# Attention scores from three row bands of the matrix array, weighing in two column halves, in-degrees counted in the convolution, and other sort boundaries

**Profiler page.** One profiled execution on the slowest core, in us unless ns is written; L12 is line 12 of the kernel. 1 busy time (PEld: TensorE's weight loads), 2 busy tenths in 40 slices (PEclk: granted clock), 3 DMA queues, 4 the chain that ended last, 5 costly groups with the idle time before them and its releaser, 6 DMA issues. The chain is left out here.

```text
span 4548.0 us, 60959 instructions
## 1 busy us (share of the span) xinstructions
PE 3210.2 (71%) x12548; PEld 1728.2 (38%) x12599; DVE 2204.8 (48%) x5702; ACT 805.6 (18%) x2034; POOL 2638.1 (58%) x2752
## 2 busy tenths in 40 slices
PE   1077767899999577777777777999555555655557
PEld 0022222355555222222222224666444444444444
DVE  7799999533333566666666663221222222222221
ACT  2011111243443111111111110000111111111111
POOL 0077774366620677777777775600367767776661
PEclk9599999888888899999999998999555555555555
DMA  6010010011100100010000000000122221122221
GB/s 263 1 23 22 23 23 15 14 24 24 24 8 0 18 17 17 17 18 17 17 17 17 17 17 19 23 0 0 26 36 37 37 36 37 38 36 35 36 35 13
DMA packets 280660, 124.86 MB, mean 27 GB/s; under 512 B 210494, under 2 KB 264254, under 8 KB 278462
## 3 DMA queue, kind: packets, MB, share of 16 engines
q0 software_dynamic: 80800, 56.75, 7.6%
q1 hardware_dynamic: 199838, 67.84, 6.4%
HBM read 82.08 MB, written 42.31 MB: 27 GB/s over the span
## 5 line engine op out<-in xcount | busy, mean ns | idle before, releaser
L899 PE MATMUL conv_ps_agg<-room 128*128 128x512 f32 x1722 | 922.8, 651 | 294.9 <-PEq L75 288.3
L854 POOL DMA_INDIRECT conv_feat<-features,conv_src x861 | 954.7, 1109 | 286.1 <-issue 252.3
L1244 POOL DMA_INDIRECT edge_half<-half_rows,edge_idx x880 | 854.4, 971 | 365.7 <-issue 262.5
L882 DVE TENSOR_TENSOR room<-conv_feat,conv_sh 128x512 f32<-128x512 f32 x861 | 597.3, 694 | 328.1 <-DVEq L75 246.9
L537 PE MATMUL adja_ps<-adja_hot_key,adja_hot_low 128*128 128x512 bf16 (+1 forms) x1950 | 440.2, 345 | 292.6 <-PEq L75 262.0
L899 PEld LDWEIGHTS conv_ps_agg<-room 128*128 128x128 f32 x1722 | 297.5, 200 | 900.3 <-issue 899.1
L1323 PE MATMUL edge_ps_s<-edge_hid,edge_hot 128*128 128x64 f32 x1760 | 415.5, 418 | 271.9 <-PEq L75 271.9
L1323 PEld LDWEIGHTS edge_ps_s<-edge_hid,edge_hot 128*128 128x128 f32 x1760 | 406.4, 330 | 367.2 <-issue 352.0
L527 DVE TENSOR_SCALAR adja_hot_key<-room 128x800 bf16<-128x800 int16 x1000 | 490.6, 491 | 0.0
L1279 DVE TENSOR_TENSOR edge_pre<-edge_ps_h,edge_half 128x256 f32<-128x256 f32 x220 | 93.1, 423 | 773.2 <-DMA edge_half<-half_rows,edge_idx 659.0
L484 POOL DMA_INDIRECT sorted_edges<-adja_pay,adja_place x352 | 354.2, 1006 | 157.8 <-issue 84.2
(11 more groups left out here) (278 smaller groups left out, 3197.1 us busy)
## 6 DMA issues: line engine op xcount, KB each, us to landing
sorted_edges<-setu_blank SPq DMA_DIRECT2D x16, 1258.0 KB, 21.3
edge_pay<-sorted_edges SPq DMA_DIRECT2D x222, 68.0 KB, 2.0
edge_half<-half_rows,edge_idx POOLq DMA_INDIRECT x880
conv_feat<-features,conv_src POOLq DMA_INDIRECT x861, 2.4
harmonics<-setu_sh SPq DMA_DIRECT2D x1, 6272.0 KB, 16.7
adja_pay<-pay_in SPq DMA_DIRECT2D x88, 68.0 KB
sorted_edges<-adja_pay,adja_place POOLq DMA_INDIRECT x352
atte_pay<-pay_in SPq DMA_DIRECT2D x76, 68.0 KB
```

The source lines that it names most:

```text
L854: pool.indirect_dma_start(feat[:, j, :], None, a.h, bass.IndirectOffsetOnAxis(src[:, j:j + 1], 0)).then_inc(s_feat[j], 16)
L882: v.tensor_tensor(msg[:, k, :].rearrange("p (i k) -> p i k", k=NSH), feat[:, j, :].unsqueeze(2).to_broadcast([P, D, NSH]), sh[:, j, :].uns ...
L899: nc.tensor.matmul(ps_agg[:, :], hot[:, j, :], msg[:, j, :], start=first, stop=True, skip_group_check=True).then_inc(s_edge_free, 1)
L1244: pool.indirect_dma_start(half[:, q, j, :], None, a.half, bass.IndirectOffsetOnAxis(idx[:, q, j:j + 1], 0)).then_inc(s_half[q], 16)
```

**Timings so far.**

| what | us |
|---|---|
| time, median of 3 runs | 4542.98 (4526.1 to 4551.56) |
| the profiled execution's own time | 4549.95 |
| its span in the trace | 4548.0 |
| TensorE busy, whole span | 3210.2 |
| attention stretch, 844 to 1476 | 632.0, TensorE busy 593.38, VectorE 243.09, ScalarE 255.62 |
| convolution and the norm behind it, 1500 to 2745 | 1245.0, TensorE busy 960.95, GpSimd 954.93 |

**Task.**

```python
h = relu(layernorm(x)); n = h / max(norm(h), 1e-12)
e = beta * sum(n[src] * n[dst], -1)                   # layer 0: attention
p = exp(e - segment_max(e, dst)[dst])
x = x + segment_sum(h[src] * (p / segment_sum(p, dst)[dst])[:, None], dst)
h = relu(layernorm(x))                                # layer 1: convolution
x = x + segment_sum(h[src][:, :, None] * Y(edge_attr_3)[:, None, :], dst).reshape(N, -1) @ W + b
h = relu(layernorm(x)); f = h                         # layer 2: ten steps
for _ in range(10):
    f = segment_sum((f * outdeg ** -0.5)[src], dst) * indeg[:, None] ** -0.5 * 0.9 + 0.1 * h
x = x + f                                             # layer 3, an edge MLP, follows
```

**Change tried.**

- The normalised features are copied into three more bands of 32 partitions at the start of the adjacency phase, the query is written to all four bands, and the scores of three chunks are issued together, each from its own band of rows into its own PSUM bank.
- The weighing of even and odd node blocks goes to output columns 0 and 64, and the final transposition becomes a matmul with a matrix that adds the two halves.
- The one-column matmuls that counted in-degrees leave the attention and stand in the convolution, once per block.
- The first two parts of the sort end at group 104 and 148 instead of 88 and 164.

```diff
-SORT_A, SORT_B = 88, 164
+SORT_A, SORT_B = 104, 148
...
+            for i in range(1, P // D):
+                sp.dma_start(m.wide[i * D:(i + 1) * D, :], m.nT).then_inc(s_bands, 16)
+            sp.wait_ge(s_bands, 16 * (P // D - 1))
...
+        BANDS, ODD = 3, 64
-        q = sb("query", [D, P], F32)
+        q = sb("query", [P, P], F32)
-        oT = sb("oT", [D + 1, P], F32)
-        ps_s = [ctx.enter_context(nc.psum_tensor(f"atte_ps_s{i}", [P, BANK], F32)) for i in range(2)]
+        oT = sb("oT", [ODD + D + 1, P], F32)
+        fold = sb("fold", [ODD + D + 1, D + 1], F32)
+        ps_s = [ctx.enter_context(nc.psum_tensor(f"atte_ps_s{i}", [P, BANK], F32)) for i in range(BANDS)]
-        ps_d = ctx.enter_context(nc.psum_tensor("atte_ps_d", [P, BANK], F32))
-        s_step, s_deg_free, s_oT, s_oT_copied = sem("s_step"), sem("s_deg_free"), sem("s_oT"), sem("s_oT_copied")
+        s_step, s_oT, s_oT_copied = sem("s_step"), sem("s_oT"), sem("s_oT_copied")
...
-            def score(n, b):
+            def score(n0):
+                group = range(n0, min(n0 + BANDS, NC))
+                for i, n in enumerate(group):
+                    c, w = CHUNKS[n]
+                    last = nc.tensor.matmul(ps_s[i][:, 0:w], q[i * D:(i + 1) * D, :], m.wide[i * D:(i + 1) * D, c:c + w],
+                                            start=True, stop=True)
+                last.then_inc(s_s, len(group))
+            def counts(n, b):
+                for i in range(w // P):
+                    last = nc.tensor.matmul(ps_a[n % 2][:, i * P:(i + 1) * P], m.adjT[:, c // P + i, bass.ds(b * P, P)],
+                                            m.identb[:, :], start=True, stop=True)
+                last.then_inc(s_a, 1)
+            def ahead(n, b):
+                    take(pe, s_scored, 2)
+                    counts(0, b)
-                    take(pe, s_deg_free)
-                take(pe, s_scored)
-                nc.tensor.matmul(ps_s[n % 2][:, 0:w], q[:, :], m.nT[:, c:c + w], start=True, stop=True).then_inc(s_s, 1)
-                for i in range(w // P):
-                    h = c // P + i
-                    counts = m.adjT[:, h, bass.ds(b * P, P)]
-                    nc.tensor.matmul(ps_d[:, 0:1], counts, m.onesb[:, 0:1], start=h == 0, stop=h == NB - 1)
-                    last = nc.tensor.matmul(ps_a[n % 2][:, i * P:(i + 1) * P], counts, m.identb[:, :], start=True, stop=True)
-                last.then_inc(s_a, 1)
+                    score(0)
+                elif n == 1:
+                    counts(1, b)
+                elif n == 2:
+                    take(pe, s_scored)
+                    counts(2, b)
+                elif n == 3:
+                    take(pe, s_scored)
+                    counts(3, b)
+                    take(pe, s_scored)
+                    score(3)
+                elif n == 4:
+                    counts(4, b)
+                elif n == 5:
+                    take(pe, s_scored)
+                    counts(5, b)
+                    score(6)
+                else:
+                    take(pe, s_scored)
+                    counts(6, b)
...
-                    last = nc.tensor.matmul(ps_o[0:D + 1, 0:P], m.hw[:, h, :], pT[:, n % 2, i * P:(i + 1) * P],
-                                            start=h == 0, stop=h == NB - 1)
+                    at = ODD * (h % 2)
+                    last = nc.tensor.matmul(ps_o[at:at + D + 1, 0:P], m.hw[:, h, :], pT[:, n % 2, i * P:(i + 1) * P],
+                                            start=h < 2, stop=h >= NB - 2)
-                    nc.tensor.transpose(ps_o[:, P:P + D + 1], oT[:, :], m.ident[0:D + 1, 0:D + 1]).then_inc(s_o, 1)
+                    nc.tensor.matmul(ps_o[:, P:P + D + 1], oT[:, :], fold[:, :], start=True, stop=True).then_inc(s_o, 1)
-                score(n, 0)
+                ahead(n, 0)
-                    score(n, b + 1)
+                    ahead(n, b + 1)
...
-                nc.scalar.activation(q[:, :], m.nT[:, bass.ds(b * P, P)], ACT.Copy, scale=m.beta[:, 0:1]).then_inc(s_q, 1)
+                nc.scalar.activation(q[:, :], m.wide[:, bass.ds(b * P, P)], ACT.Copy, scale=m.beta[:, 0:1]).then_inc(s_q, 1)
-                if n == NC - 1:
-                    nc.scalar.activation(m.indeg[:, bass.ds(b, 1)], ps_d[:, 0:1], ACT.Copy).then_inc(s_deg_free, 1)
-            act.sem_inc(s_deg_free, 1)
-                v.tensor_tensor_reduce(out=sc[:, c:c + w], in0=ps_s[n % 2][:, 0:w], in1=pen[:, n % 2, 0:w],
+                v.tensor_tensor_reduce(out=sc[:, c:c + w], in0=ps_s[n % BANDS][:, 0:w], in1=pen[:, n % 2, 0:w],
...
-                v.tensor_copy(oT[:, :], ps_o[0:D + 1, 0:P]).then_inc(s_oT_copied, 1)
+                v.tensor_copy(oT[:, :], ps_o[0:ODD + D + 1, 0:P]).then_inc(s_oT_copied, 1)
+            run(v.memset(ps_o[:, 0:P], 0.0))
+            run(v.memset(fold[:, :], 0.0))
+            for at in (0, ODD):
+                run(v.tensor_copy(fold[at:at + D + 1, :], m.ident[at:at + D + 1, at:at + D + 1]))
...
+            def incoming(b):
+                take(pe, s_deg_free)
+                for h in range(NB):
+                    last = nc.tensor.matmul(ps_d[:, :], m.adjT[:, h, bass.ds(b * P, P)], m.onesb[:, 0:1],
+                                            start=h == 0, stop=h == NB - 1)
+                last.then_inc(s_deg, 1)
...
             pe.wait_ge(s_w, 32)
             pe.sem_inc(s_edge_free, AHEAD)
+            pe.sem_inc(s_deg_free, 1)
             lo, hi = bounds(pe, 0)
+            incoming(0)
             first_round()
             other_rounds(lo, hi)
             with pe.Fori(1, NB) as b:
                 lo, hi = bounds(pe, b)
                 first_round()
                 weights()
+                incoming(b)
                 other_rounds(lo, hi)
             weights()
...
+            def received(b):
+                take(act, s_deg)
+                nc.scalar.activation(m.indeg[:, bass.ds(b, 1)], ps_d[:, 0:1], ACT.Copy).then_inc(s_deg_free, 1)
...
                 outgoing(b, 0)
                 sources(lo + UN)
                 weighted(b - 1)
+                received(b)
                 other_sources(b, lo, hi)
             sums()
             weighted(NB - 1)
```

More of the change, by code:

```diff
@@ L200, in _ @@
             sp.dma_start(m.x[:, :, :], a.x.rearrange("(h p) c -> p h c", p=P)).then_inc(s_x, 16)
-            sp.dma_start(m.beta[:, :], a.beta.rearrange("(a b) -> a b", a=1).to_broadcast([D, 1])).then_inc(s_w, 16)
+            sp.dma_start(m.beta[:, :], a.beta.rearrange("(a b) -> a b", a=1).to_broadcast([P, 1])).then_inc(s_w, 16)
             sp.dma_start(srcp[:, :], a.src.rearrange("(p t) -> p t", p=P)).then_inc(s_srcp, 16)
@@ L505, in adjacency_phase @@
         s_read = [sem(f"s_read{i}") for i in range(2)]
+        s_bands = sem("s_bands")
         def bounds(eng, w):
@@ L817, in convolution_phase @@
         ps_o = ctx.enter_context(nc.psum_tensor("conv_ps_o", [P, D], F32))
+        ps_d = ctx.enter_context(nc.psum_tensor("conv_ps_d", [P, 1], F32))
         s_w, s_lane, s_src, s_feat_free = sem("s_w"), sem("s_lane"), sem("s_src"), sem("s_feat_free")
@@ L824, in convolution_phase @@
         s_agg, s_t, s_aggT, s_o, s_done = sem("s_agg"), sem("s_t"), sem("s_aggT"), sem("s_o"), sem("s_done")
-        s_junk = sem("s_junk")
+        s_junk, s_deg, s_deg_free = sem("s_junk"), sem("s_deg"), sem("s_deg_free")
         def bounds(eng, b):
@@ L969, in _ @@
             sources(lo + UN)
+            received(0)
             other_sources(0, lo, hi)
@@ L1482, in program @@
         m.x = sb("x", [P, NB, D], F32)
-        m.beta = sb("beta", [D, 1], F32)
+        m.beta = sb("beta", [P, 1], F32)
         m.ends = sb("ends", [P, T, 2], I16)
```

**Outcome.** Run time went down by 3.1%.

| | before | after |
|---|---|---|
| time, median (lowest to highest), 4 runs each | 4545.77 (4526.1 to 4551.56) | 4390.44 (4388.02 to 4435.48) |
| ratio after to before | | 0.9685, 95% interval 0.9653 to 0.9718 |
| adjacency phase, to the first query | 844.3 | 868.8 |
| attention, first query to last result | 633.5 | 374.9 |
| convolution, first gather to last sum | 1245.9 | 1332.6 |

The kernel is 3.2% faster. The span fell by 158 us: attention gave 259 us, the adjacency phase took 24 us of it back, the convolution 87 us; the rest of the phases together gave some 10 us. The times of phases come from one profiled execution of each kernel.

What follows compares the result with a forecast made beforehand. TensorE was taken to bound attention, busy 593 of 632 us. Saving 100 us over 25 blocks, less some 20 us for the sort and 5 us for counts, gave 75 us less: 4467 us, range 4370 to 4570.

Steps and rivals of the forecast that it cites:

- its net of 75 us less: Whole kernel: 100 us saved in attention, against some 20 us for the sort and 5 us for counts, giving 4467 us.
- a bound of one third to two thirds on the score time: Attention scores: strictly ordered passes save one third, full overlap of three bands two thirds; 2.2 to 4.4 us per block.
- the 2.3 to 3.1 us that the forecast allowed: Attention weighing: the column halves take 2.3 to 3.1 us off each block of 6.25 chunks.
- I count on about 4: Attention: of 5 to 8 us possible per block of 25 us, about 4 are saved, 100 us over 25 blocks.
- a TensorE with shorter work has more gaps and is likelier to sit at the half clock: Attention: one reason, beside block handoffs and VectorE and ScalarE nearing the limit, for counting on only about 4 us.
- The forecast's rival: Attention: overlap comes but clock stays half; attention 690 us, kernel about 4620; chance of slower by over 0.5%: 0.14.
- the counts in the convolution run in TensorE's slack; I allow 5 us: Convolution: in-degree counting moved there fits in TensorE's idle time and costs 5 us.
- The sort: Adjacency phase: 64 more scatters and the band copies push the scatters' end to 862 us; phase ends some 20 us later.
- the new deal: Sort's new boundaries: 64 more scatters in the adjacency phase, counted in the some 20 us set against the gain.

**Why the prediction had the direction right and two of its terms wrong.**

The forecast was 4467 us, within 4370 to 4570; the measured 4390.44 us lies inside, near the lower end. That is luck in part: its net of 75 us less hides two large errors of opposite sign, 159 us too little saved in attention and 82 us too little lost in the convolution. Had the convolution lost only 5 us, the kernel would have come to some 4308 us, outside the range.

**The main cause, right in kind.** The kernel became faster because TensorE, which bound attention, runs matmuls of different row bands and of different column halves side by side. The forecast held that no row showed such overlap and put a bound of one third to two thirds on the score time. It was close to the upper bound: three chunks of scores take 1.13 us from three bands, where one chunk had held TensorE for 1.06 us and three take 2.81 us when all read one band. The Trainium skill, TensorEngine Tiling (Array Packing), section Key Properties, says that different tiles can execute weight loads and matmuls in parallel; these 1.13 us against 2.81 us agree. With all scores put back on one band attention took 550 us in place of 375; with only the weighing put back in one column group, 418 us. Eight weighing matmuls go from 1.06 to 0.63 us, 2.7 us per block, inside the 2.3 to 3.1 us that the forecast allowed.

**The step that failed first: of 5 to 8 us that the matmuls of a block would save, "I count on about 4", 100 us in all.** Measured are 10.3 us per block (633.5 / 25 = 25.3 to 374.9 / 25 = 15.0, the first and last blocks included), 259 us. The reason given, that a TensorE with shorter work has more gaps and is likelier to sit at the half clock, came out the other way: the mean clock of attention went from 0.81 to 0.95, at a busy share that fell from 94% to 85%. In the kernel before, TensorE runs at half the clock for a stretch behind all 24 block ends that have a block behind them; after the change behind 6 of 24; with all scores put back on one band behind 23 of 24.

At the full clock the bands save 2.81 - 1.13 = 1.68 us per group, two groups per block, 84 us over 25 blocks; with neither bands nor halves attention took 585 us at 0.81, and with the bands alone 418 us at 0.95, 167 us less. The other half, 83 us, goes with the clock. An estimate from the two means agrees: 0.81 means 38% of 585 us at half the clock and 0.95 means 10% of 418 us, and the time lost to it is half of each stretch, 111 and 21 us, a difference of 90. No run changed the clock alone, and why it stays up with the bands is open: at the same busy share of 90% it was 0.95 with the bands and 0.77 without. Another 48 us were gone already with neither bands nor halves; scores in groups of three and the counts that left attention account for some 38 of them by an estimate from the rows. The forecast's rival, a half clock throughout with a time near 4620 us, did not come about in attention in any of these kernels whose bands were in use.

**The step that failed second: "the counts in the convolution run in TensorE's slack; I allow 5 us".** The convolution grew by 87 us. The mean slack of TensorE in that phase is real (busy 963 of 1246 us before), but the 25 matmuls of a block stand in one burst of 2.7 us at its boundary, behind the weight matmuls of the block before. At the boundary near 1760 us the message slots fill, VectorE stands for 3.75 us, and GpSimd, whose gathers set the pace, for 3.20 us; over the phase the waits ahead of the gathers that the profile puts down to GpSimd's sequencer go from 31 to 141 us. Without the counting the convolution took 1213 us and the kernel 4284 us. With 128 columns of ones streamed in place of one, the burst is as long, but the mean clock goes from 0.89 to 0.95 and the convolution from 1333 to 1280 us. So of 119 us, 67 are about the bursts themselves (24 in the phase, 2.7 us each) and 52 go with the clock, which falls to half behind all 24 one-column bursts and behind 3 of 24 with 128 columns. That the convolution without counts is 33 us shorter than it was before the change stays unexplained; its gathers took 1056 ns on average where they had taken 1109.

**The sort, right in size and wrong in role.** The forecast had the adjacency phase end 20 us later, with the last of 64 more scatters near 862; it ended 24.5 us later, with the last scatter issued at 860.9. But the forecast booked the new deal as a cost only. With the old boundaries the shorter attention had to wait for its 304 scatters: it took 456 us in place of 375, and the kernel 4458 us. The deal is part of the gain: without it 67 us on balance are lost. It costs 13.5 us in the adjacency phase; the other 11 us stand with the old boundaries too (855.3 against 844.3 us), and 7 of them are the later start of the scatters behind the copies of the bands.

**What to carry to other kernels.**

A side engine's work that was hidden under a phase becomes its floor when the phase shrinks: before shortening a phase, compare its new length with what every other engine still has to do in it (here 304 scatters, 445 us, against 375 us). Work moved into an engine's mean slack need not be free: here 25 matmuls in one burst at each block boundary passed straight through to the engine that sets the pace. When TensorE's matmuls are made to overlap, the clock has to be read again in the trace: here it rose in attention and fell in the convolution, and in attention it was worth about as much as the overlap of the bands, by an estimate.

**What the runs showed of the hardware.**

- fp32 matmuls from three row bands ran side by side: three chunks in 1.13 us, where one chunk took 1.12 us before and three from one band take 2.81 us. With two column halves eight weighing instructions took 0.63 us in place of 1.06.
- Matmuls with a 128x128 bf16 weight load each cost nearly the same for one moving column as for 128: 25 of them took 2.67 and 2.72 us. The granted clock behind them differed: it fell to half behind 24 of 24 bursts with one column and behind 3 of 24 with 128, and its mean over the convolution was 0.89 and 0.95.
- In attention the mean clock was 0.95 with TensorE busy for 85% (bands and halves) and 0.81 with TensorE busy for 93 to 94% (neither of them, and before). At a busy share of 90% it was 0.95 with bands alone and 0.77 with halves alone.
- The gathers of the convolution last 0.94 to 1.47 us in all kernels, and their mean moved between 1056 and 1109 ns with no change to the gathers themselves.
